# A decoder layer with 32 experts on one core: a reordered round, a down projection that starts its second output tile early, and slot tables filled four experts at a time

## The edit

Four things are altered. Matmuls that fill the slot table take four experts at once: 16 of 128 x 128 by 64 columns in place of 64 of 128 x 32 by 16, and only the four diagonal blocks of each result hold slots, which four VectorE adds of 32 partitions take up in place of one; `tables` copies from four partition blocks. In the rounds the first value projection goes before the second query and key projection, half of the first output projection is moved ahead of the third group of scores, and several other pieces change their places on PE, ACT and DVE. Three small operations for the routing weights (`share`) are done later. In `down`, the second token tile is summed over the first two tiles of F before the third is waited for.

```diff
@@ -36,6 +36,7 @@
 PARTS = ((0, 0), (0, 1), (1, 0))
 LOW, HIGH = 32, CAP // 32
 QUARTERS = P // LOW
+SETS = NX // QUARTERS
 ROUND = 1.5 * 2 ** 28
 HALF_CODE = N // 2
 
@@ -180,6 +181,7 @@
         hot_low = hots[:, 0:TT * NX * LOW].rearrange("p (n a) -> p n a", a=LOW)
         hot_high = hots[:, TT * NX * LOW:TT * NX * (LOW + HIGH)].rearrange("p (n a) -> p n a", a=HIGH)
         slots = sb("slots", [P, NX, HIGH])
+        set_slots = slots[:, 0:SETS, :]
         ends = z[:, :, :].rearrange("p t n -> p (t n)")[:, 0:4 * NX * CC].rearrange("p (k e c) -> p k e c", k=4, e=NX)
         slot_code, tok, tok0, empty = ends[:, 0], ends[:, 1], ends[:, 2], ends[:, 3]
         idx_from = sb("idx_from", [P, NX, CC], I32)
@@ -221,7 +223,7 @@
         ps_out2 = (ps_a, ps_c)
         ps_gate = ps_b[:, 0:TT * NX].rearrange("p (t e) -> p t e", t=TT)
         ps_pos = ps_a[:, 0:TT * NX]
-        ps_slot = ps_c[0:LOW, :].rearrange("p (e h) -> p e h", e=NX)
+        ps_slot = ps_c[:, :].rearrange("p (g a h) -> p g a h", g=SETS, a=QUARTERS)
         ps_h = (bank[0:2], bank[2:4])
         ps_y = bank[4:8]
 
@@ -615,17 +617,29 @@
                 mm.then_inc(pv_mm, 1)
 
 
-            def project(b, t, cross, route):
-                if t == 0:
-                    if isinstance(b, int) and b == 0:
-                        pe.wait_ge(w_split_lo, O1 + 1)
-                    pe.wait_ge(o_lo, count(b, EC, EC))
-                    if route:
-                        pe.wait_ge(rt_exp, count(b - 2, 1, 1))
-                elif cross:
+            def project_part(b, t, chunks):
+                for n, (a, c) in enumerate(PARTS):
+                    for i in chunks:
+                        mm = pe.matmul(ps_wo[t][:, :], o[:, a, i, t * P:(t + 1) * P], wo[:, c, i, :],
+                                       start=(n == 0 and i == 0), stop=(n == 2 and i == EC - 1), skip_group_check=True)
+                return mm
+
+            def project_begun(b, route):
+                if isinstance(b, int) and b == 0:
+                    pe.wait_ge(w_split_lo, O1 + 1)
+                pe.wait_ge(o_lo, count(b, EC, EC // 2))
+                if route:
+                    pe.wait_ge(rt_exp, count(b - 2, 1, 1))
+                project_part(b, 0, range(EC // 2))
+
+            def project_ended(b):
+                pe.wait_ge(o_lo, count(b, EC, EC))
+                project_part(b, 0, range(EC // 2, EC)).then_inc(wo_mm, 1)
+
+            def project(b, cross):
+                if cross:
                     pe.wait_ge(s2_dve, count(b - 1, 2, 1))
-                split_mm(ps_wo[t][:, :], lambda a, i: o[:, a, i, t * P:(t + 1) * P],
-                         lambda c, i: wo[:, c, i, :], EC).then_inc(wo_mm, 1)
+                project_part(b, 1, range(EC)).then_inc(wo_mm, 1)
 
             def ctx_kv(b, route):
                 pe.wait_ge(ct_lo, count(b, 1, 1))
@@ -693,9 +707,12 @@
                 pe.wait_ge(rt, count(b, RT, CODED))
                 if cross:
                     pe.wait_ge(ln2, count(b + 1, 7, TT))
-                for e in range(NX):
+                for g in range(SETS):
                     for t in range(TT):
-                        mm = pe.matmul(ps_slot[:, e, :], hot_low[:, t * NX + e, :], hot_high[:, t * NX + e, :],
+                        experts = slice(t * NX + g * QUARTERS, t * NX + (g + 1) * QUARTERS)
+                        mm = pe.matmul(ps_slot[:, g].rearrange("p a h -> p (a h)"),
+                                       hot_low[:, experts, :].rearrange("p e a -> p (e a)"),
+                                       hot_high[:, experts, :].rearrange("p e a -> p (e a)"),
                                        start=(t == 0), stop=(t == TT - 1))
                 mm.then_inc(slot_mm, 1)
 
@@ -719,15 +736,15 @@
                 pair(scores, -1)
                 pair(weigh, -4)
                 if head:
+                    values(b, 0)
                     qk_pair(b, 1)
-                    values(b, 0)
                 if route:
                     gate(f, cross)
-                if cross:
-                    cross_q(u, route)
 
                 pair(scores, 0)
                 pair(weigh, -3)
+                if cross:
+                    cross_q(u, route)
                 if head:
                     qk_pair(b, 2)
                     values(b, 1)
@@ -738,6 +755,8 @@
                 pair(weigh, -2)
                 if head:
                     qk_pair(b, 3)
+                if tail:
+                    project_begun(t, route)
                 if route:
                     positions(f, cross)
 
@@ -746,21 +765,21 @@
                 if head:
                     qk_pair(b, 4)
                 if tail:
-                    project(t, 0, cross, route)
+                    project_ended(t)
 
                 pair(scores, 3)
                 if tail:
-                    project(t, 1, cross, route)
+                    project(t, cross)
                 pair(weigh, 0)
                 if cross:
                     cross_weigh(u, route)
                 if head:
                     qk_pair(b, 5)
+
+                pair(scores, 4)
                 if cross:
                     cross_project(u, 0, tail)
                     cross_project(u, 1, tail)
-
-                pair(scores, 4)
                 pair(weigh, 1)
                 if head:
                     values(b, 2)
@@ -793,15 +812,25 @@
 
             def down(e, k):
                 pe.wait_ge(ew_lo_dn, count(e, 1, 1))
-                for c in range(CC):
-                    past(pe, y_done, count(e, CC, c - 3))
-                    for f in range(FC):
-                        if c == 0:
-                            pe.wait_ge(h_lo, count(e, FC, f + 1))
+                def tokens(c, features):
+                    for f in features:
                         for n, (a, w) in enumerate(PARTS):
                             mm = pe.matmul(ps_y[c][:, :], hT[:, a, f, c * P:(c + 1) * P], ew_dn[:, k, w, f, :],
-                                           start=(f == 0 and n == 0), stop=(f == FC - 1 and n == 2))
-                    mm.then_inc(y_mm, 1)
+                                           start=(f == 0 and n == 0), stop=(f == FC - 1 and n == 2),
+                                           skip_group_check=True)
+                    return mm
+
+                past(pe, y_done, count(e, CC, -2))
+                for f in range(FC - 1):
+                    pe.wait_ge(h_lo, count(e, FC, f + 1))
+                    tokens(0, (f,))
+                tokens(1, range(FC - 1))
+                pe.wait_ge(h_lo, count(e, FC, FC))
+                for c in range(2):
+                    tokens(c, (FC - 1,)).then_inc(y_mm, 1)
+                for c in range(2, CC):
+                    past(pe, y_done, count(e, CC, c - 3))
+                    tokens(c, range(FC)).then_inc(y_mm, 1)
 
             def expert(e, k, landed):
                 up_gate(e, k, landed)
@@ -965,10 +994,10 @@
                 pair(heads_out, -5)
                 if route:
                     split_x2(f)
+                if cross:
+                    split_x1(u)
                 if head:
                     qk_out(b, 0)
-                if cross:
-                    split_x1(u)
                 if first:
                     piece_hi(Q1)
                     piece_hi(K1)
@@ -976,19 +1005,19 @@
                 pair(probs_hi, -2)
                 if cross:
                     kv2_hi(u)
+                pair(exps, -1)
                 pair(heads_out, -4)
-                pair(exps, -1)
-                if head:
+                if head:
+                    values_hi(b, 0)
                     qk_out(b, 1)
-                    values_hi(b, 0)
                 if second:
                     piece_hi(O1)
 
                 if cross:
                     q2_high(u)
+                pair(probs_hi, -1)
                 if route:
                     gate_exp(f)
-                pair(probs_hi, -1)
                 pair(heads_out, -3)
                 pair(exps, 0)
                 if head:
@@ -1284,6 +1313,8 @@
                 step(b, 10)
                 vec.tensor_tensor(sel_sum[:, 1, :], sel_sum[:, 0, :], sel[:, 0, :], ALU.add).then_inc(rt, 1)
 
+            def share(b):
+                by_row = lambda ap: ap.unsqueeze(2).to_broadcast([P, TT, NX])
                 vec.tensor_reduce(w_sum[:, :], top_p[:, :, :], AX.X, ALU.add).then_inc(rt, 1)
                 step(b, 12)
                 vec.reciprocal(w_rsum[:, :], w_sum[:, :]).then_inc(rt, 1)
@@ -1331,17 +1362,26 @@
                 if isinstance(b, int) and b == 0:
                     dve.wait_ge(st_zero, 16)
                 past(dve, slot_done, count(b, 1))
-                vec.tensor_tensor(slots[0:LOW, :, :], slots[0:LOW, :, :], ps_slot[:, :, :], ALU.add).then_inc(slot_done, 1)
+                for a in range(QUARTERS):
+                    own = slice(a * LOW, (a + 1) * LOW)
```

(30 more changed lines are left out.)

## What the kernel has to compute

```python
x = _layernorm(x + _L0_attn_ref(x, Wq, bq, Wk, bk, Wv, bv, Wo, bo))
x = _layernorm(x + _L0_xattn_ref(ctx_1024, ctx_1024, x, mask, x_Wv, x_Wk, x_Wq, x_Wo, x_bo))
x = _layernorm(x + _L0_ffn_ref(x, gate_weight, gate_up_proj, down_proj))

def _L0_ffn_ref(hidden_states, gate_weight, gate_up_proj, down_proj):   # TOP_K 8, 32 experts, CAPACITY 512
    probs = jax.nn.softmax(x @ gate_weight.T, axis=-1)
    topw, topi = jax.lax.top_k(probs, TOP_K)
    topw = topw / topw.sum(-1, keepdims=True)
    oh = jax.nn.one_hot(flat_e, E, dtype=jnp.int32)
    pos = (jnp.cumsum(oh, axis=0) * oh).sum(-1) - 1
    buf = jnp.zeros((E, CAPACITY, H), x.dtype).at[flat_e, pos].set(flat_x, mode='drop')
    gate, up = jnp.split(jnp.einsum('ech,efh->ecf', buf, gate_up_proj), 2, axis=-1)
    eo = jnp.einsum('ecf,ehf->ech', jax.nn.silu(gate) * up, down_proj)
    tok_out = eo.at[flat_e, pos].get(mode='fill', fill_value=0)
    return (tok_out * flat_w[:, None]).reshape(N, TOP_K, H).sum(1)
```

## The kernel as it stood

| what | value |
|---|---|
| median of three runs | 2038.67 us (2036.64 to 2045.73) |
| the profiled execution's own time | 2036.19 us |
| its span in the trace | 2034.1 us |
| PE busy | 1793.0 us (88%) |
| DVE, ACT, POOL busy | 63%, 59%, 38% |
| mean granted TensorE clock | 0.952 |
| DMA, mean over the span | 168 GB/s |

### One profiled run, no edit

How to read it: one execution, slowest core, us unless ns; L and a number is a source line. 1 busy time by engine, 2 the same in 40 slices (tenths; PEclk the granted TensorE clock), 3 DMA queues, 4 the chain that set the end, 5 groups by cost and what they waited for, 6 DMA issues and landing times.

```text
span 2034.1 us, 40256 instructions
## 1 busy us (share of the span) xinstructions
PE 1793.0 (88%) x13680; PEld 1034.9 (51%) x13680; DVE 1283.1 (63%) x2553; ACT 1192.3 (59%) x2991; POOL 766.5 (38%) x669
## 2 busy tenths in 40 slices
PE   6899999999999999999997339999999999999990
PEld 4566666666666666566654214444444444444440
DVE  5577788888887888788877634444444444444434
ACT  6888887788777877887785213333333333333324
POOL 1222222223222222222221125556666666655622
PEclk8999999999999999999997559999999999999995
DMA  6654765465546554655457369999999999999939
GB/s 211 138 103 96 148 132 132 90 148 130 130 90 147 127 124 96 145 126 122 104 130 172 104 158 241 239 238 229 226 228 231 226 226 226 240 239 234 192 53 340
DMA packets 609445, 341.37 MB, mean 168 GB/s; under 512 B 505328, under 2 KB 536048, under 8 KB 609392
## 3 DMA queue, kind: packets, MB, share of 16 engines
q1 hardware_dynamic: 580448, 270.42, 56.1%
q0 software_dynamic: 28944, 70.27, 16.4%
HBM read 158.67 MB, written 60.29 MB: 108 GB/s over the span
## 4 chain that ended last, share of the span: by engine, by line
PE 54%; DVE 17%; ACT 15%; issue 9%; DMA 2%; SPq 1%; POOL 1%; DVEq 1%; ACTq 0%; POOLq 0%
PE bank L548 40%; PE bank L802 10%; ACT arena_p L865 4%; DVE stage L1098 3%; ACT stage L883 3%; ACT arena_q L845 3%; DVE s_neg L1128 2%; PE bank L586 2%; PE bank L610 1%; ACT arena_wo L1088 1%; DVE arena_wo L1509 1%; DVE arena_a L1502 1%; ACT arena_a L855 1%; DVE ct L1098 1%; DVE xt L1098 1%
## 5 line engine op out<-in xcount | busy, mean ns | idle before, releaser
L548 PE MATMUL bank<-xt,arena_wo 128*128 128x256 f16 x3072 | 365.1, 276 | 35.1 <-ACT arena_q L845 20.3
L1098 DVE SCALAR_TENSOR_TENSOR arena_wo<-stage,arena_wo 128x3072 f16<-128x3072 f32 (+2 forms) x74 | 181.9, 2462 | 319.6 <-ACT arena_wo L940 304.5
L548 PEld LDWEIGHTS bank<-xt,arena_wo 128*128 128x128 f16 x3072 | 296.7, 99 | 99.5 <-ACT arena_q L845 26.7
L1556 POOL TENSOR_TENSOR arena_q<-arena_q 128x512 f16<-128x512 f32 x128 | 168.6, 1317 | 370.9 <-ACT arena_q L845 354.5
L1638 POOL DMA_INDIRECT acc_rows<-arena_wo,cur_to x128 | 202.6, 1583 | 254.4 <-ACT arena_wo L1072 225.2
L865 ACT ACTIVATE arena_p<-bank,s_neg 128x256 f32<-128x256 f32 x512 | 236.5, 482 | 77.6 <-DVE s_neg L1128 77.5
L802 PE MATMUL bank<-arena_wo 128*128 128x512 f16 x1152 | 259.4, 379 | 21.7 <-DVE arena_wo L1509 21.7
L548 PE MATMUL bank<-arena_v,arena_wo 128*128 128x512 f16 x1152 | 253.5, 381 | 23.8 <-DMA arena_v<-arena_p 23.8
L1560 POOL TENSOR_TENSOR arena_a<-o,arena_a 128x256 f16<-128x256 f32 x128 | 91.2, 712 | 455.8 <-ACT arena_a L855 455.8
L1098 DVE SCALAR_TENSOR_TENSOR stage<-arena_p,s_rden,stage 128x256 f16<-128x256 f32 x512 | 230.8, 510 | 39.8 <-ACT stage L883 39.8
L548 PE MATMUL bank<-arena_q,arena_wo 128*128 128x512 f16 x1152 | 251.3, 379 | 0.0
(11 more groups left out here) (145 smaller groups left out, 2326.1 us busy)
## 6 DMA issues: line engine op xcount, KB each, us to landing
stage<-wguT SPq DMA_DIRECT2D x32, 1536.0 KB
stage<-wdnT SPq DMA_DIRECT2D x32, 768.0 KB
xt<-xT SPq DMA_DIRECT2D x16, 512.0 KB, 4.7
xr<-x_rows SPq DMA_DIRECT2D x16, 512.0 KB, 4.1
stage<-ctxT SPq DMA_DIRECT2D x16, 512.0 KB, 3.8
acc_rows<-x SPq DMA_DIRECT2D x16, 512.0 KB, 3.0
x_rows<-stage SPq DMA_DIRECT2D x32, 256.0 KB, 3.4
arena_wo<-acc_rows SPq DMA_DIRECT2D x8, 1024.0 KB, 10.8
```

The lines of the kernel that those rows point to most:

```text
L548: mm = pe.matmul(out_ap, lhs(a, i), rhs(c, i), start=(n == 0 and i == 0), stop=(n == 2 and i == chunks - 1))
L1098: return vec.scalar_tensor_tensor(out=dst, in0=src, scalar=scale, in1=hi, op0=ALU.mult, op1=ALU.subtract)
L1556: gp.tensor_tensor(qk[:, j % 2, 1, :], qk32[:, j % 2, :], qk[:, j % 2, 0, :], ALU.subtract).then_inc(qk_lo, 1)
```

## Timing with the edit

New time over old: 0.9612, so faster.

The kernel with the change takes 1961.78 us (median of four runs, 1960.99 to 1964.19), the one before 2041.64 us in the same comparison. The ratio is 0.9612, with a 95% interval of 0.9585 to 0.9639: 79 us less. The forecast was 1984 us with a range of 1955 to 2015 us. In the traces the span goes from 2034.1 to 1962.1 us, only 72 us, since the profiled executions (2036.19 and 1964.19 us) are not the medians.

A forecast was written before the change was run, and what follows sets the result against it. The prediction took TensorE to bound the kernel in rounds and experts. Its terms, 35 us in the rounds plus 20 us among the experts minus 1 us for tables, gave 54 us less, 1984 us, range 1955 to 2015 us.

The forecast's parts named there:

- TensorE sets the pace, and the kernel gets shorter by what it stops waiting for or stops doing: In both halves: TensorE is busy 186.9 of 200 us in the rounds and 534.9 of 550 us among the experts.
- 30.5 us (scores for exponentials): In the rounds, 23 waits of TensorE; with the projection's eviction waits, up to about 45 us could go.
- 14.7 us (second query and key projection for an eviction): In the rounds, 11 waits of TensorE for the first projection's eviction, to be filled with work needed anyway.
- Half of 64 us credited in the rounds, 35 us: Rounds: about 45 us of waits and 19 us of slot filling, about half credited since new waits will appear.
- 19 us for the shorter slot filling: Slot filling in each of 16 rounds: 1.76 us falls to about 0.6 us, 1.2 us less each.
- feed VectorE a little more: Rounds: four adds in place of one and the later normalisation add a little VectorE work; no separate size.
- 20 us among the experts: Down projections: six matmuls moved ahead cover 0.7 us waits, 21.7 us in all; DMA may take back a few microseconds.
- 1 us for the tables at the end: Tables after the last round: about 1 us more, for their smaller copies.
- The strongest way to a slower kernel: Cross-attention delayed, TensorE waits 4 us or more in 16 rounds, DMA takes the experts' gain: about 2067 us; slower, chance 0.04.

## Review

### Why the prediction was right, and where its sum was off

**The outcome.** 79 us less, by 0.9612 (0.9585 to 0.9639), against a forecast of about 54 us less. The main cause is the new order in which the engines do their pieces of a round: that order alone gives 0.9681, 65 us; the new down projection alone gives 0.9892, 22 us; the slot tables filled four experts at a time cost when they are the only change, 1.0043. The product is 0.9618. The direction and the mechanism for the two large parts were forecast; that the sum was off by no more than 25 us owes something to luck, as a gain that did not come (the tables) and one that was not forecast (the clock) went opposite ways.

**TensorE sets the pace, and the kernel gets shorter by what it stops waiting for or stops doing.** The first half held, the second did not where a wait followed (next paragraph). Waits of 30.5 us (scores for exponentials) and 14.7 us (second query and key projection for an eviction) were named as the target; they fell to 2.5 us and nothing. Twelve rounds went from 816.1 to 774.0 us.

**Half of 64 us credited in the rounds, 35 us.** The half was a guess, not worked out. The rounds gave 48.7 us: 3.4 us up to the first slot filling, 42.1 us in twelve rounds and 3.2 us in the last three. The size was off in two places that went opposite ways. The 64 us held 19 us for the shorter slot filling, and that gave nothing: with the tables alone changed, the wait for VectorE's split of x, right behind the filling, rose from 0.3 to 2.3 us, and the four adds of 1.17 us in place of one of 0.67 us made rounds 0.7 us longer. The order without the tables has rounds of 63.7 us where the whole change has 64.3. The remark that the adds "feed VectorE a little more" was right in kind; that they stand right ahead of the split that TensorE waits for, in a list of VectorE's without a gap, was not seen. On the other side the order gave more than half: with it alone TensorE's waits fell from 4.2 to about 0.9 us a round, and a round got 4.3 us shorter on average, of which 0.8 us is clock. New waits did appear in the whole change (1.84 and 0.8 us a round against 4.2 us of old ones), as forecast.

**The clock was no term of the sum.** In six of the twelve rounds of the kernel before, the wait of 2 us ahead of the third group of scores was followed by some 3.4 us at a granted clock of 0.50, the lower of its two levels, which made them 68.8 us in place of 67.3: 9.4 us in all that the sum did not hold. The trace before showed it: the row of 600 to 800 us that the prediction used has a clock of 0.98. Any of three single moves that shortened this wait to 1.3 us or less at that place (half an output projection ahead of it, a value projection ahead of the second query and key projection, or the three routing operations moved away) brought the last eleven of the twelve rounds to one length and a clock of 1.00.

**What filled the wait of 2 us was not chiefly the half projection.** The prediction gave it that part. Put back in one piece in the finished kernel, it costs 0.15 us a round, the scores wait 0.9 us, and the clock stays up; the time is 1970 us against 1962, intervals overlapping. One move that does shorten this wait is that of three small VectorE operations for the routing weights, which alone gave 0.9879 and brought it from 2.07 to 0.7 us: one of them took 1.07 us in its old place beside a GpSimd operation and takes 0.23 us in the new one, and ScalarE had waited 1.21 us behind it before it could go on to the exponentials.

**20 us among the experts.** It was 27.1 us. The prediction took the recorded waits, 21.7 us, and gave some back for DMA. DMA took back 0.6 us, one wait for gathered rows: its share went from 0.94 to 1.00 over the experts, 226 GB/s, and TensorE was busy 747.7 of 748.6 us. And a wait costs more than its record, 0.68 us plus some 0.16 us for the last matmul's record with nothing started under it; with only the down projection changed the experts got 26.8 us shorter.

**1 us for the tables at the end.** Not settled: between the last filling and the first expert the traces show 25.7 us before and 28.5 us after, but the same kernel run twice differs there by 1.7 us, and over all traces the stretch takes 25.7 to 28.4 us with the old copies and 26.0 to 28.5 us with the new.

**The strongest way to a slower kernel**, a new wait of 4 us or more from the later normalisation and query projection, did not occur: the cross-attention's query projection waits 0.15 us for its transposed input, as before, where it was 0.2 us at most in the ten rounds compared.

**What stays open.** The three single moves (value projection, routing operations, half projection) give 21, 25 and 19 us, but each of these contains the same 9.4 us of clock. With that counted once they add up to 46 us of the order's 65, if they add up at all, which no run shows; what the other moves (exponentials earlier on ScalarE, the cross-attention's projections and normalisation later) give was not tried one by one. Why a wait of 2 us is followed by the halved clock in some rounds and not in others is open too.

**A version that beats both.** With the four adds moved into the next round, behind the split of x1, the kernel takes 1945.93 us, 0.9544 (0.9522 to 0.9566), in rounds of 62.65 us. Moved only behind the split of x they gave nothing (1961.67 us), since the input of the expert gate waited for VectorE's same gapless list.

### What to carry to other kernels

A saving on the busiest engine is worth nothing where the next wait of that engine takes it up: look at what the engine does right behind the shortened piece, and how long the other engine's list before that wait runs without a gap. In such a list every operation counts, a small one too if it stands beside GpSimd work (0.23 us became 1.07 us here), and moving it behind the last result that somebody waits for can pay more than its own length (1.6 us a round for adds of 1.17 us). Price a wait of TensorE with more than its recorded length: the last matmul's record with nothing beneath it, and, after waits of some 2 us, a stretch at half the clock that the mean clock of a round gives away. Such a stretch in turn costs only where no later wait takes it up.

### What the runs showed of the hardware that was not expected

- After a wait of 1.99 us of an otherwise busy TensorE the granted clock was 0.50 for some 3.4 us; after one of 2.07 us in the next round it was not. In the versions whose waits at that place were 1.3 us or less none of the last eleven rounds fell under 1.00. Elsewhere the clock also fell behind a wait of 2.32 us for the split of x (in four of twelve rounds, with the tables alone changed) and in three versions in the first of the twelve rounds, behind waits of 1.79 to 1.92 us for DMA, but never behind the 1.84 us of the whole change.
- Matmuls of 512 columns are recorded with 379 ns but start every 216 ns; a break in their row cost 0.86 us where 0.68 us were recorded.
- A VectorE operation of 128 x 64 fp32 elements took 1074 ns beside a GpSimd operation and 226 ns elsewhere.
- A stretch of halved clock at the head of a round made 24 matmuls 1.54 us longer (4.33 in place of 2.79 us) and the round no longer (67.96 us both times), as the next waits shrank by nearly as much, 1.47 us.
- Filling by 64 matmuls with 32 x 16 results took 1.88 us (29 ns each), by 16 with 128 x 64 results 0.56 us (35 ns each). Four VectorE adds of 32 x 128 took 1.17 us, one of 32 x 512 took 0.67 us.
